# Moving the first expert's input matmuls into run four, and the last state sums ahead of the third expert

## The chip, the cores and the metric

The kernel runs on all 8 cores of one Trainium2 chip. Each core takes 4 of the 32 images and runs the same program. The time is the device time of the slowest core, in microseconds (us); lower is better.

## What is computed

The reference is one block of a vision tower: a token step with attention over 4x4 pixel windows, a state-space stage (two passes, forward and backward, over two sequences of 256 tokens per half) and a mixture of 16 experts. The change touches the seam between the last two. What stands on both sides of it, cut to what matters:

```python
def step(h, t):                       # state space, one step per token
    dA = jnp.exp(dtt[..., None] * A)
    h = h * dA + dtt[..., None] * Bt[:, :, None, :] * xt[..., None]
    y = jnp.einsum('bhpn,bhn->bhp', h, Ct)
...
y = ys.transpose(1, 0, 2, 3).reshape(Bsz, L, DI_) + xi * D_skip
y = y * jax.nn.silu(z)
return y @ out_w.T + out_b
...
h1 = jnp.einsum('bsd,edh->bseh', x, w1)
h2 = jnp.einsum('bsd,edh->bseh', x, w2)
hidden = jax.nn.silu(h1) * h2
expert_out = jnp.einsum('bseh,eho->bseo', hidden, w3)
return jnp.einsum('bseo,bse->bso', expert_out, dispatch)
```

All experts are computed for every token; `dispatch` holds two weights other than zero per token.

## The kernel before

A core holds its tokens as 128 partitions (two halves of 64 channels) by 512 columns, in two column groups j = 0 and 1 of 256. The state-space stage is four runs r = 0 to 3 (forward and backward, for j = 0 and 1). Each run has 16 chunks k of 128x512, taken in pairs, so chunk n = 16r + k goes from 0 to 63. For each chunk TensorE (PE) spreads the input over the partitions (`spread_dx`, L842, "the spread") into PSUM bank n mod 4; VectorE (DVE) multiplies by B (`inject`, L1309) and scans (`scan`, L1317); GpSimd (POOL) multiplies by C (`times_c`, L1254); and TensorE sums the states (`sum_states`, L885, matmul L890) into a y bank, four chunks m = 0 to 3 making a quad, each chunk with its own 32 output partitions. The last two chunks of a run, 62 and 63 in run four, are scanned and multiplied one by one (`PIECES`, L46).

When the last quad of run four is summed, DVE gates it (`gated`, L1325), PE projects it (`project_out`, L902), DVE adds it to h (`add_backward`, L1331), and a layer norm for j = 1 follows: `centre` (L816), ScalarE's (ACT) square (L1065), `variance` (L822), root, scale. The tokens of j = 0 are finished earlier, inside run four, and are copied by ACT (`copy_tokens`, L1152).

The expert stage is 32 steps, n = 16j + e. `expert_in` (L921, matmul L935) makes h1 and h2 in two PSUM banks; ACT applies silu to h1 (`silu_hidden`, L1167); POOL multiplies it by the dispatch weights (`weigh_act`, L1268); DVE multiplies by h2 (`gate_hidden`, L1406); and PE multiplies by w3 and accumulates (`expert_out`, L943), which stands three experts behind the input (`LAG`, L53). A step is one instruction on ACT, POOL and DVE. In the trace each float32 matmul of PE has two records, so an expert's input is 4, and four state sums are 8.

The order on every engine is written out by hand. Tables (`PE_AT`, L50; `PE_LAST`, L75; and their like for the other engines) say behind which pair k of a run, or behind which expert e, an extra step is issued. Engines meet through semaphores; S("scan") counts chunks scanned, S("ch") chunks multiplied by C, S("h1_act") and S("hidden") experts past silu and past gating. PSUM has 8 banks: 0 to 3 hold the chunks, 4 and 5 the two y banks, 6 and 7 small results. In run four banks 6 and 7 are last used by the norm of j = 0 (L768 to L771).

Of the kernel before, what the change touches and what calls it, by code (L numbers as in the profile page):

```python
# [21 lines left out]
ALU = mybir.AluOpType  # L22
ACT = mybir.ActivationFunctionType
# [12 lines left out]
EXPERTS, HID = 16, 128  # L36
# [7 lines left out]
LANDINGS, DECAYS, STATES, HIDDENS, ACTS = 8, 8, 16, 4, 4  # L44
# [6 lines left out]
    {"skip": 0, "xi": 0, "dtp": 1, "b": 2, "c": 2, "conv": 3},  # L51
    {"skip": 1, "out": 0, "variance": 0, "xi": 1, "dtp": 2, "b": 3, "c": 3},
    {"skip": 1, "out": 0, "variance": 0, "xi": 1, "dtp": 2, "b": 3, "c": 3},  # L53
    {"skip": 1, "out": 0, "centre": 1, "variance": 1, "gate": 2, "turn": 4},
]
ACT_AT = [
    {"square": 1, "root": 1, "silu": 2, "softplus": 3, "parts": 5},
# [17 lines left out]
PE_LAST = {"states": 1, "out": 2, "centre": 3, "variance": 3, "gate": 5, "turn": 9}  # L75
# [24 lines left out]
class Core:  # L100
# [46 lines left out]
    def take(self, words, dtype=F32):  # L147

        at, self.used = self.used, self.used + words
        assert self.used <= self.arena_words, self.used  # L150
        view = self.arena[:, at:at + words]
        return view if dtype == F32 else view.bitcast(dtype)
# [571 lines left out]
class Tower:  # L724
# [2 lines left out]


    def __init__(self, core):
        take = core.take  # L730
        self.landing = take(LANDINGS * WIDE)
        later = [take(WIDE) for _ in range(4)]
        later_rows = take(4 * WIDE // 2, BF16)
        self.conv, self.gate = take(COLS), take(WIDE)
        self.square = [take(T) for _ in range(2)]
        self.rstd = [take(T) for _ in range(2)]
        self.xi, self.zs, self.bm, self.cm = ([take(WIDE)] for _ in range(4))
        self.soft, self.dt, self.dx, self.rest = (take(WIDE) for _ in range(4))
        self.parts = [take(WIDE // 2, BF16) for _ in range(3)]
        self.rows = [take(4 * WIDE // 2, BF16)]  # L740
        self.decay = take(DECAYS * WIDE)
        for pair, tile in zip((self.xi, self.zs, self.bm, self.cm), later):
            pair.append(tile)
        self.rows.append(later_rows)
        self.state = take(STATES * WIDE)
        self.tokens = [take(WIDE) for _ in range(2)]
        self.first, self.second = (take(PICKS * EXPERTS) for _ in range(2))
        self.top, self.pick, self.second_top, self.gap = (take(PICKS) for _ in range(4))
        self.dispatch = take(PICKS * EXPERTS)
        self.turned = [take(T) for _ in range(2)]  # L750
        self.act_h = [take(WIDE) for _ in range(ACTS)]
        self.hidden = [take(WIDE) for _ in range(HIDDENS)]
        self.taps = [take(128) for _ in range(3)]
        self.dx_bank = core.bank(0, 4)
        self.dt_rows = [core.nc.dram_tensor(f"dt_rows{r}", (DI, WIDE), F32).ap() for r in range(len(RUNS))]
        self.y_bank = [core.bank(b) for b in (4, 5)]
        self.low_bank = core.bank(6)
        self.high_bank = core.bank(7)
        self.z_bank = [self.y_bank[1]] + [self.high_bank] * 3
        self.b_bank = [self.y_bank[0]] + [self.high_bank] * 3  # L760
        self.h1_bank = [core.bank(b) for b in (0, 1)]
        self.h2_bank = [core.bank(b) for b in (6, 7, 2, 3)]
        self.d_rows = [core.nc.dram_tensor(f"d_rows{j}", (EXPERTS, WIDE), F32).ap() for j in range(2)]

    def norm_banks(self, i):


        if i in (0, 1, 5):  # L768
            bank = {0: self.y_bank[0], 1: self.high_bank, 5: self.y_bank[1]}[i]
            return bank[:, 0:T], bank[:, T:2 * T]  # L770
        return self.low_bank[:, 0:T], self.high_bank[:, 0:T]  # L771
# [31 lines left out]
def tower_tensor(pe, core, t, S):  # L803
# [3 lines left out]
    def centre(i):  # L807

        j = i % 2
        if i < 2:  # L810
            pe.wait_ge(core.sem("h_out"), j + 1)
        if i == 0:
            pe.wait_ge(core.sem("s_scaled"), STEPS)
        if i >= 4:
            pe.wait_ge(S("h_out"), j + 1)
        pe.matmul(t.norm_banks(i)[0], p("center"), half(h, j), start=True, stop=True).then_inc(S("centred"), 1)  # L816
# [96 lines left out]
    def turn_dispatch(j):  # L913
        if j == 0:
            pe.wait_ge(core.weights_in, 48)
        pe.wait_ge(S("dispatch"), j + 1)
        for i in range(T // 128):
            mm = pe.transpose(t.route_banks(j)[1][:, 128 * i:128 * i + 128], t.dispatch[:, 32 * i:32 * i + 32], core.ident[:, :])
        mm.then_inc(S("turned"), 1)

    def expert_in(j, e):  # L921

        n = EXPERTS * j + e
        if e == 0:
            pe.wait_ge(S("tokens"), 4 * j + 4)
        if n == 0:
            pe.wait_ge(core.weights_in, 48)
        if n in (0, 2):
            pe.wait_ge(S("scan"), SP * 4 - 2 + n)
        for which, bank, name, used in ((0, t.h1_bank, "h1_mm", "h1_act"), (1, t.h2_bank, "h2_mm", "hidden")):  # L930
            if n >= len(bank):
                pe.wait_ge(S(used), n - len(bank) + 1)
        for which, bank, name in ((0, t.h1_bank, "h1_mm"), (1, t.h2_bank, "h2_mm")):
            side = slice(64 * which, 64 * which + 64)
            pe.matmul(bank[n % len(bank)], core.w_raw[side, e * HID:(e + 1) * HID], t.tokens[j][side, :], start=True, stop=True)              .then_inc(S(name), 1)  # L935

    def expert_out(n):
        j, e = divmod(n, EXPERTS)
# [26 lines left out]
    def rest():  # L965
        project_in(0, "z")
        centre(1)
        variance(1)
        for r in range(4):
            at = PE_AT[r]  # L970
            if r > 0:
                sum_states(r - 1, 3, 0, 1)
                sum_states(r - 1, 3, 2, 2)
                sum_states(r - 1, 3, 3, 3)
            for k in range(PAIRS):
                if k + 2 < PAIRS:
                    spread_dx(r, k + 2)
                elif r < 3:
                    spread_dx(r + 1, k + 2 - PAIRS)
                if k == at["skip"]:  # L980
                    skip(r)
                if k in (2, 4, 6):
                    sum_states(r, k // 2 - 1)
                if k == at.get("out"):
                    project_out(r - 1)
                if k == at.get("centre"):
                    centre(4)
                if k == at.get("variance"):
                    variance(r + 1)
                if k == at.get("gate"):  # L990
                    gate_logits(0)
                if k == at.get("turn"):
                    turn_dispatch(0)
                if k == at.get("xi"):
                    project_in(r + 1, "xi")
                    project_in(r + 1, "z")
                for name in ("dtp", "b", "c"):
                    if k == at.get(name):
                        project_xi(r + 1, name)
                if k == at.get("conv"):  # L1000
                    convolve()
        for e in range(EXPERTS):
            expert_in(0, e)
            if e == PE_LAST["states"]:
                sum_states(3, 3, 0, 1)
                sum_states(3, 3, 2, 2)
            if e == PE_LAST["states"] + 1:
                sum_states(3, 3, 3, 3)
            if e >= LAG:
                expert_out(e - LAG)  # L1010
            if e == PE_LAST["out"]:
                project_out(3)
            if e == PE_LAST["centre"]:
                centre(5)
            if e == PE_LAST["variance"]:
                variance(5)
            if e == PE_LAST["gate"]:
                gate_logits(1)
            if e == PE_LAST["turn"]:
                turn_dispatch(1)  # L1020
        for e in range(EXPERTS):
            expert_in(1, e)
            expert_out(EXPERTS + e - LAG)
        for n in range(2 * EXPERTS - LAG, 2 * EXPERTS):
            expert_out(n)
# [29 lines left out]
def tower_scalar(act, core, t, S):  # L1055
# [107 lines left out]
    def silu_hidden(n):  # L1163
        act.wait_ge(S("h1_mm"), n + 1)
        if n >= ACTS:
            act.wait_ge(S("hidden"), n - ACTS + 1)
        act.activation(t.act_h[n % ACTS], t.h1_bank[n % 2], ACT.Silu).then_inc(S("h1_act"), 1)  # L1167

    def split(r):

# [116 lines left out]
def tower_vector(dve, core, t, S):  # L1287
# [113 lines left out]
    def gate_hidden(n):  # L1401
        dve.wait_ge(S("h2_mm"), n + 1)
        dve.wait_ge(S("act_d"), n + 1)
        if n >= HIDDENS:
            dve.wait_ge(S("expert_mm"), n - HIDDENS + 1)
        dve.tensor_tensor(t.hidden[n % HIDDENS], t.h2_bank[n % 4], t.act_h[n % ACTS], ALU.mult).then_inc(S("hidden"), 1)  # L1406

    def add_experts(j):
        dve.wait_ge(S("expert_mm"), EXPERTS * (j + 1))
# [239 lines left out]
```

## Time and profile before

| | us |
|---|---|
| median of 3 runs | 279.23 |
| lowest, highest | 277.54, 285.47 |
| the profiled execution | 278.14 |
| span of its slowest core (core 0) | 276.3 |
| spans of its other cores | 270.0 to 272.7 |

The span runs from the first to the last instruction of a core, so 278.14 is 1.8 above the span of core 0: what lies around the span. The trace below is of core 0 where no other core is named, and its times count from the start of that core's span.

### The profile page before, as it was taken

What the parts mean: (1) busy time and instruction counts of PE and PEld (TensorE: products, weight loads), DVE (VectorE), ACT (ScalarE), POOL (GpSimd) and SP (SyncE); (2) the same over time, 40 slices, a digit from 0 to 9 for tenths busy, and PEclk for the clock granted to TensorE, in tenths of its full rate; (3) what the DMA queues carried; (4) which work ended last, traced back from release to release, by engine and by line L of the source; (5) the groups of instructions that cost most, each with busy time, mean ns of one, the idle gap of its engine ahead of it and who ended that gap; (6) DMA issues with size and microseconds to landing.
All of it is one profiled execution on the core that took longest, in us unless ns stands there. A gap on an engine that the chain in (4) does not pass through costs nothing.

```text
span 276.3 us, 2682 instructions; the slowest of 8 cores (270.0 to 276.3 us)
## 1 busy us (share of the span) xinstructions
PE 209.7 (76%) x806; PEld 72.0 (26%) x810; DVE 200.0 (72%) x222; ACT 145.6 (53%) x224; POOL 156.4 (57%) x99
## 2 busy tenths in 40 slices
PE   0899989888466876579549884778069899999991
PEld 0534343224113421114102320113002233233320
DVE  0436597796486999999988999999997457444441
ACT  1374761168843697956963697445601185333330
POOL 0007433504140479977399639976368457777771
PEclk9999988999857999597957997597755999999999
DMA  6999200000059745897079924996004824554400
GB/s 120 305 289 317 114 0 0 1 0 4 35 155 223 174 106 151 154 246 163 26 175 203 233 68 108 212 238 147 0 5 132 249 78 156 157 168 164 141 0 20
DMA packets 12146, 36.18 MB, mean 131 GB/s; under 512 B 1348, under 2 KB 3684, under 8 KB 11876
## 3 DMA queue, kind: packets, MB, share of 16 engines
q1 hardware_dynamic: 12132, 36.01, 49.6%
q8 instruction: 6, 0.10, 0.2%
q14 instruction: 8, 0.07, 0.1%
HBM read 33.06 MB, written 1.38 MB: 125 GB/s over the span
## 4 chain that ended last, share of the span: by engine, by line
PE 35%; DVE 26%; issue 10%; POOL 8%; ACT 5%; POOLq 1%; DVEq 0%; ACTq 0%
PE psum L935 12%; DVE arena L1317 9%; PE psum L943 6%; DVE psum L1309 6%; PE psum L639 4%; POOL arena L1254 3%; PE psum L890 3%; PE psum L857 3%; DVE arena L471 2%; DVE arena L479 2%; PE psum L585 1%; PE psum L832 1%; ACT arena L1138 1%; PE psum L883 1%; POOL arena L1042 1%
## 5 line engine op out<-in xcount | busy, mean ns | idle before, releaser
L1254 POOL TENSOR_TENSOR arena<-arena 128x1024 f32<-128x1024 f32 (+1 forms) x36 | 75.6, 2116 | 35.2 <-DVE arena L1317 33.5
L1317 DVE TENSOR_TENSOR_SCAN arena<-arena,psum 128x1024 f32<-128x1024 f32 (+1 forms) x36 | 73.3, 2045 | 3.7 <-DVE psum L1309 1.6
L1138 ACT ACTIVATE arena<-arena,neg_a 128x510 f32<-128x510 f32 x64 | 41.8, 709 | 19.9 <-DMA arena<-dt_rows 19.5
L1268 POOL TENSOR_TENSOR arena<-arena 128x512 f32<-128x512 f32 x32 | 40.4, 1268 | 16.0 <-ACT arena L1167 16.0
L1309 DVE TENSOR_TENSOR psum<-psum,arena 128x1024 f32<-128x1024 f32 x32 | 38.7, 1211 | 3.2 <-PE psum L857 2.5
L1406 DVE TENSOR_TENSOR arena<-psum,arena 128x512 f32<-128x512 f32 x32 | 21.9, 689 | 25.0 <-POOL arena L1268 24.3
L935 PE MATMUL psum<-arena,w_raw 64*128 64x512 f32 x128 | 37.7, 670 | 0.0
L1167 ACT ACTIVATE arena<-psum 128x512 f32<-128x512 f32 x32 | 19.0, 597 | 34.8 <-PE psum L935 34.8
L890 PE MATMUL psum<-arena,pack 128*32 128x512 f32 x128 | 26.3, 799 | 8.8 <-POOL arena L1254 8.8
L861 PE MATMUL psum<-arena,rsel 96*128 96x512 bf16 x48 | 16.6, 431 | 17.1 <-DVE arena L1317 17.1
L857 PE MATMUL psum<-arena,psel 128*128 128x512 bf16 x44 | 15.2, 499 | 10.1 <-POOL arena L1050 4.1
L943 PE MATMUL psum<-arena,w 128*64 128x256 f32 x128 | 20.7, 404 | 1.4 <-DVE arena L1406 1.4
L639 PE MATMUL psum<-arena,wv_folded 128*128 128x512 f32 x32 | 18.2, 704 | 1.1 <-DMA arena<-in_xin 1.1
L237 POOL TENSOR_TENSOR arena<-arena 128x2048 f32<-128x2048 f32 x1 | 4.6, 4564 | 21.6 <-DMA arena<-in_xin 21.6
L639 PE MATMUL psum<-arena,wk_folded 128*128 128x512 f32 x32 | 16.6, 661 | 0.2 <-DVE arena L454 0.2
L250 POOL TENSOR_TENSOR arena<-arena 128x1024 f32<-128x1024 f32 x2 | 4.7, 2360 | 18.6 <-ACT arena L318 18.6
L840 PE MATMUL psum<-arena,pack 128*128 128x512 f32 x24 | 13.3, 657 | 2.1 <-ACT arena L1081 1.4
L935 PEld LDWEIGHTS psum<-arena,w_raw 64*128 64x128 f32 x128 | 10.2, 193 | 14.4 <-issue 13.4
L258 POOL TENSOR_TENSOR arena<-arena 128x512 f32<-128x512 f32 x5 | 6.7, 1349 | 12.1 <-DVE arena L471 12.0
L277 ACT ACTIVATE arena<-arena 128x1024 f32<-128x1024 f32 x8 | 8.4, 1051 | 9.1 <-DMA arena<-in_xin 7.8
L314 ACT ACTIVATE arena<-psum 128x1024 f32<-128x1024 f32 x8 | 8.1, 1016 | 9.6 <-PE psum L639 9.6
L943 PEld LDWEIGHTS psum<-arena,w 128*64 128x64 f32 x128 | 6.4, 134 | 24.5 <-DVE arena L1406 20.6
(166 smaller groups left out, 286.3 us busy)
## 6 DMA issues: line engine op xcount, KB each, us to landing
arena<-dt_rows SPq DMA_DIRECT2D x32, 512.0 KB, 7.4
arena<-d_rows SPq DMA_DIRECT2D x14, 512.0 KB, 3.7
arena<-in_xin SPq DMA_DIRECT2D x8, 512.0 KB, 12.1
arena<-arena SPq DMA_DIRECT2D x12, 128.0 KB, 5.3
pack<-in_params SPq DMA_DIRECT2D x1, 1178.0 KB, 17.8
w_raw<-in_wmoe SPq DMA_DIRECT2D x1, 1024.0 KB, 19.2
dt_rows<-arena SPq DMA_DIRECT2D x4, 256.0 KB, 2.0
arena<-d_rows SPq DMA_DIRECT2D x4, 256.0 KB, 4.1
```

Source lines behind the costliest of these rows:

```text
L639: mm = pe.matmul(dst[:, b * BANK:(b + 1) * BANK], weights, source[:, b * BANK:(b + 1) * BANK], start=True, stop=True)
L857: mm = pe.matmul(wide(t.dx_bank, n, 1), core.psel[:, 128 * k:128 * k + 128], t.parts[part], start=(part == 0), stop=(part == 2))
L890: mm = pe.matmul(t.y_bank[r % 2][32 * m:32 * m + 32, :], p("ysel", 32 * j, 32), wide(t.state, 4 * quad + m, 1), start=False, stop=(j == 3))
L935: pe.matmul(bank[n % len(bank)], core.w_raw[side, e * HID:(e + 1) * HID], t.tokens[j][side, :], start=True, stop=True) .then_inc(S(name), 1)
L943: mm = pe.matmul(t.y_bank[j][64 * q:64 * q + 64, 0:T], core.w3[:, 64 * e:64 * e + 64], t.hidden[n % HIDDENS][:, q * T:(q + 1) * T], start= ...
L1138: act.activation(by_seq(wide(t.decay, n, 1))[:, :, 1:T], by_seq(wide(t.landing, n, 1))[:, :, 1:T], ACT.Exp, scale=core.neg_a[:, at:at + 1] ...
L1167: act.activation(t.act_h[n % ACTS], t.h1_bank[n % 2], ACT.Silu).then_inc(S("h1_act"), 1)
L1254: pool.tensor_tensor(part, part, t.cm[r % 2].unsqueeze(1).to_broadcast([128, w, WIDE]), ALU.mult).then_inc(S("ch"), w)
L1268: pool.tensor_tensor(part, part, wide(t.landing, n, 1), ALU.mult).then_inc(S("act_d"), 1)
L1309: dve.tensor_tensor(pair, pair, t.bm[r % 2].unsqueeze(1).to_broadcast([128, 2, WIDE]), ALU.mult).then_inc(S("inject"), 2)
L1317: dve.tensor_tensor_scan(wide(t.state, n, w), wide(t.decay, n, w), wide(t.dx_bank, n, w), 0.0, ALU.mult, ALU.add)\
L1406: dve.tensor_tensor(t.hidden[n % HIDDENS], t.h2_bank[n % 4], t.act_h[n % ACTS], ALU.mult).then_inc(S("hidden"), 1)
```

## The change

It does three things on PE, and renames banks for that; no instruction is added or removed.

1. The input of expert 0 is issued in run four, behind the last spread (behind pair k = 5), instead of behind the last pair of the run. It writes banks 7 (h1) and 6 (h2) instead of 0 and 6, so it waits no longer for S("scan").
2. Expert 1 writes banks 0 and 2 and waits for 63 chunks scanned (before: 1 and 7, and no wait of its own). Expert 2 writes 1 and 3 and waits for 64. From expert 3 on the h1 banks alternate between 0 and 1, the h2 banks go 6, 7, 2, 3. Expert 3 now waits for one hidden.
3. The last state sum (chunk m = 3, S("ch") of 64) is issued right behind the other three, behind expert 1's input, and not behind expert 2's.

```diff
-    {"skip": 1, "out": 0, "centre": 1, "variance": 1, "gate": 2, "turn": 4},
+    {"skip": 1, "out": 0, "centre": 1, "variance": 1, "gate": 2, "turn": 4, "expert": 5},
...
-        self.h1_bank = [core.bank(b) for b in (0, 1)]
-        self.h2_bank = [core.bank(b) for b in (6, 7, 2, 3)]
...
+    def h1_bank(self, n):
+
+        return self.high_bank if n == 0 else self.core.bank((n - 1) % 2)
+
+    def h2_bank(self, n):
+
+        return self.core.bank((6, 2, 3)[n] if n < 3 else (6, 7, 2, 3)[(n - 3) % 4])
...
-        if n in (0, 2):
+        if n in (1, 2):
             pe.wait_ge(S("scan"), SP * 4 - 2 + n)
-        for which, bank, name, used in ((0, t.h1_bank, "h1_mm", "h1_act"), (1, t.h2_bank, "h2_mm", "hidden")):
-            if n >= len(bank):
-                pe.wait_ge(S(used), n - len(bank) + 1)
...
+        if n >= 3:
+            pe.wait_ge(S("h1_act"), n - 1)
+        if n == 3:
+            pe.wait_ge(S("hidden"), 1)
+        if n >= 5:
+            pe.wait_ge(S("hidden"), n - 3)
...
+                if k == at.get("expert"):
+                    expert_in(0, 0)
...
         for e in range(EXPERTS):
-            expert_in(0, e)
+            if e > 0:
+                expert_in(0, e)
             if e == PE_LAST["states"]:
                 sum_states(3, 3, 0, 1)
                 sum_states(3, 3, 2, 2)
-            if e == PE_LAST["states"] + 1:
                 sum_states(3, 3, 3, 3)
```

The order of TensorE from the last spread of run four (L861) to the projection of its output (L902), as it was; L935 are expert inputs (two matmuls each), L890 state sums:

```order
L861 MATMUL psum<-arena,rsel 128x512 [waits tower_scan] x2
L890 MATMUL psum<-arena,pack 32x512 [waits tower_ch]
L890 MATMUL psum<-arena,pack 32x512 x3
L935 MATMUL psum<-arena,w_raw 128x512 [waits tower_scan,weights_in,tower_tokens]
L935 MATMUL psum<-arena,w_raw 128x512 x3
L890 MATMUL psum<-arena,pack 32x512 [waits tower_ch]
L890 MATMUL psum<-arena,pack 32x512
L890 MATMUL psum<-arena,pack 32x512 [waits tower_ch]
L935 MATMUL psum<-arena,w_raw 128x512 [waits tower_h1_act,tower_scan]
L935 MATMUL psum<-arena,w_raw 128x512
L890 MATMUL psum<-arena,pack 32x512 [waits tower_ch]
L902 MATMUL psum<-arena,pack 64x256 [waits tower_gated]
```

The same stretch of TensorE in the changed kernel, whose lines are L867 for the spread, L896 for the sums, L944 for expert inputs and L908 for the projection:

```order
L867 MATMUL psum<-arena,rsel 128x512 [waits tower_scan] x2
L944 MATMUL psum<-arena,w_raw 128x512 [waits weights_in,tower_tokens]
L944 MATMUL psum<-arena,w_raw 128x512
L896 MATMUL psum<-arena,pack 32x512 [waits tower_ch]
L896 MATMUL psum<-arena,pack 32x512 x3
L944 MATMUL psum<-arena,w_raw 128x512 [waits tower_scan]
L944 MATMUL psum<-arena,w_raw 128x512
L896 MATMUL psum<-arena,pack 32x512 [waits tower_ch]
L896 MATMUL psum<-arena,pack 32x512
L896 MATMUL psum<-arena,pack 32x512 [waits tower_ch] x2
L944 MATMUL psum<-arena,w_raw 128x512 [waits tower_scan]
L944 MATMUL psum<-arena,w_raw 128x512
```

One expert input has gone from behind the third quad's sums to ahead of them; the next one stands alone there and has a wait for the scan; the fourth chunk's sum has joined the other three ahead of expert 2's input. The order on the other engines is as it was.

## Rows read from the trace of the kernel before

**Rows 1.** The page: the span, and the granted clock of TensorE in 40 slices.
```profile
span 276.3 us, 2682 instructions; the slowest of 8 cores (270.0 to 276.3 us)
...
PEclk9999988999857999597957997597755999999999
```
**Rows 2.** The chain that ended last, inside the expert stage: start, us, what.
```profile
240.76 1.06 PE psum L935 x4
241.82 0.58 PE psum L943 x4
242.40 1.06 PE psum L935 x4
```
**Rows 3.** Timeline of PE, core 0: start, us, what, times, [idle before <- releaser].
```profile
205.16 1.03 PE L861 MATMUL psum<-arena,rsel 96*128 96x512 bf16 x2 [1.01 <-DVE arena L1317]
207.64 1.94 PE L890 MATMUL psum<-arena,pack 128*32 128x512 f32 x8 [1.45 <-POOL arena L1254]
209.51 3.79 PE L935 MATMUL psum<-arena,w_raw 64*128 64x512 f32 x8
213.22 1.31 PE L890 MATMUL psum<-arena,pack 128*32 128x512 f32 x6
214.46 1.13 PE L935 MATMUL psum<-arena,w_raw 64*128 64x512 f32 x4
215.52 1.04 PE L890 MATMUL psum<-arena,pack 128*32 128x512 f32 x2
217.35 0.65 PE L902 MATMUL psum<-arena,pack 128*64 128x256 f32 x4 [0.78 <-DVE arena L1325]
...
219.57 0.70 PE L816 MATMUL psum<-h,pack 128*128 128x256 f32 x2
220.75 0.70 PE L822 MATMUL psum<-arena,pack 128*128 128x256 f32 x2 [0.47 <-ACT arena L1065]
```
**Rows 4.** Timeline of ACT, core 0.
```profile
198.49 1.72 ACT L1152 ACTIVATE arena<-x_norm 64x256 f32<-64x256 f32 x4
...
215.62 0.60 ACT L1167 ACTIVATE arena<-psum 128x512 f32<-128x512 f32 x1 [1.70 <-PE psum L935]
220.31 0.39 ACT L1065 ACTIVATE arena<-psum 128x256 f32<-128x256 f32 x1 [4.09 <-PE psum L816]
```
**Rows 5.** Timeline of DVE, core 0: the last two scans, then the gate and hidden 0.
```profile
209.94 1.22 DVE L1317 TENSOR_TENSOR_SCAN arena<-arena,psum 128x512 f32<-128x512 f32 x1
...
211.08 1.19 DVE L1317 TENSOR_TENSOR_SCAN arena<-arena,psum 128x512 f32<-128x512 f32 x1
...
216.60 0.69 DVE L1325 TENSOR_TENSOR arena<-psum,arena 128x512 f32<-128x512 f32 x1 [4.33 <-PE psum L890]
217.21 0.68 DVE L1406 TENSOR_TENSOR arena<-psum,arena 128x512 f32<-128x512 f32 x1
```
**Rows 6.** Timeline of POOL, core 0.
```profile
211.24 2.48 POOL L1254 TENSOR_TENSOR arena<-arena 128x512 f32<-128x512 f32 x2
213.69 2.49 POOL L1268 TENSOR_TENSOR arena<-arena 128x512 f32<-128x512 f32 x2
...
221.32 1.27 POOL L1268 TENSOR_TENSOR arena<-arena 128x512 f32<-128x512 f32 x1 [3.70 <-ACT arena L1167]
```
**Rows 7.** Stages of core 0: window, us, busy (x) of PE, PEld, DVE, ACT, POOL, PEclk, DMA.
```profile
212.00:213.00 1.00, 1.00 (x4) 0.00 (x0) 0.27 (x1) 0.21 (x1) 1.00 (x2) 0.50 0.03 10
213.00:214.00 1.00, 1.00 (x8) 0.19 (x6) 0.00 (x0) 0.60 (x1) 1.00 (x2) 0.61 0.89 365
```
**Rows 8.** Core 5: the timeline of PE, then two stages.
```profile
203.99 1.94 PE L890 MATMUL psum<-arena,pack 128*32 128x512 f32 x8 [1.45 <-POOL arena L1254]
205.85 3.21 PE L935 MATMUL psum<-arena,w_raw 64*128 64x512 f32 x8
...
207.00:208.00 1.00, 1.00 (x6) 0.49 (x4) 1.00 (x2) 0.04 (x1) 0.96 (x2) 0.50 0.31 119
208.00:209.00 1.00, 1.00 (x5) 0.07 (x3) 0.62 (x1) 0.56 (x1) 1.00 (x2) 0.82 0.00 0
```

More of the change, by code:

```diff
@@ L729, in __init__ @@
     def __init__(self, core):
-        take = core.take
+        take, self.core = core.take, core
         self.landing = take(LANDINGS * WIDE)
@@ L927, in expert_in @@
             pe.wait_ge(core.weights_in, 48)
-        if n in (0, 2):
+        if n in (1, 2):
             pe.wait_ge(S("scan"), SP * 4 - 2 + n)
-        for which, bank, name, used in ((0, t.h1_bank, "h1_mm", "h1_act"), (1, t.h2_bank, "h2_mm", "hidden")):
-            if n >= len(bank):
-                pe.wait_ge(S(used), n - len(bank) + 1)
-        for which, bank, name in ((0, t.h1_bank, "h1_mm"), (1, t.h2_bank, "h2_mm")):
+        if n >= 3:
[4 more added lines that the diff above has]
+            pe.wait_ge(S("hidden"), n - 3)
+        for which, bank, name in ((0, t.h1_bank(n), "h1_mm"), (1, t.h2_bank(n), "h2_mm")):
             side = slice(64 * which, 64 * which + 64)
-            pe.matmul(bank[n % len(bank)], core.w_raw[side, e * HID:(e + 1) * HID], t.tokens[j][side, :], start=True, stop=True)              .then_inc(S(name), 1)
+            pe.matmul(bank, core.w_raw[side, e * HID:(e + 1) * HID], t.tokens[j][side, :], start=True, stop=True)\
+              .then_inc(S(name), 1)
     def expert_out(n):
@@ L1166, in silu_hidden @@
             act.wait_ge(S("hidden"), n - ACTS + 1)
-        act.activation(t.act_h[n % ACTS], t.h1_bank[n % 2], ACT.Silu).then_inc(S("h1_act"), 1)
+        act.activation(t.act_h[n % ACTS], t.h1_bank(n), ACT.Silu).then_inc(S("h1_act"), 1)
     def split(r):
@@ L1405, in gate_hidden @@
             dve.wait_ge(S("expert_mm"), n - HIDDENS + 1)
-        dve.tensor_tensor(t.hidden[n % HIDDENS], t.h2_bank[n % 4], t.act_h[n % ACTS], ALU.mult).then_inc(S("hidden"), 1)
+        dve.tensor_tensor(t.hidden[n % HIDDENS], t.h2_bank(n), t.act_h[n % ACTS], ALU.mult).then_inc(S("hidden"), 1)
     def add_experts(j):
```

## The prediction

> **What bounds the kernel now.** I read the page first, then the chain of waits, and then the timelines of the engines around the seam that the change touches. The last quarter of the span is the expert stage, and there the chain is TensorE alone: an expert input of 1.06 us and an expert output of 0.58 us take turns, one expert every 1.64 us, with no idle time between them [rows 2]. In that stage a microsecond that TensorE gains ahead of the first experts is a microsecond of the end, as long as nothing else becomes late. So the question is how early TensorE gets through the seam, and the place to measure it is the start of the output projection of run four (L902 at 217.35), or of the centring behind it (L816 at 219.57). From there on the order and the waits are nearly the same in both kernels, and a shift at 217.35 travels to the end.
>
> In the seam TensorE does this [rows 3]: the last spread until 206.19; idle 1.45 until POOL releases the third quad's sums at 207.64; the inputs of experts 0 and 1 from 209.51; three state sums from 213.22; the input of expert 2 from 214.46; the fourth state sum from 215.52, ending at 216.56; idle 0.78 while DVE gates; the projection at 217.35. The reader is to see two holes, 1.45 and 0.78, and that the expert inputs fill what would be a third one: DVE finishes chunk 62 only at 211.16 and chunk 63 at 212.27 [rows 5], and POOL is done with chunk 63 at 213.72 [rows 6].
>
> The same work has two prices. Two expert inputs take 3.71 us from 209.51 to 213.22, 1.86 each; later one takes 1.06 [rows 2, 3]. The granted clock says why: 0.50 (1.2 GHz) in 212 to 213, 0.61 on average in 213 to 214 [rows 7], so it returned to full (2.4 GHz) near 213.8, after TensorE had been busy without a gap since 207.64. On core 5 TensorE was busy from 203.99 and the clock was back within 208 to 209, at about 208.4 by its mean of 0.82 [rows 8]. The return came 6.2 us after the start of the busy stretch on the one and 4.4 us on the other. The page's clock row falls and rises like this all through the span [rows 1].
>
> **Part 1: expert 0's input into the first hole.** What it waits for is there: the tokens were copied by 200.21 [rows 4]. It starts at 206.19, takes 1.86 at the low clock and ends at 208.05. The hole is 1.45 long, so the third quad's sums start 0.4 late and end at 209.9. Nobody needs them then; the next thing TensorE may do comes at 211.2. This costs nothing. ACT can make silu of expert 0 about 3 us earlier, but POOL comes to it only after its last multiplication by C, at 213.69 as before [rows 6], so nothing on that side gets earlier. No DMA is issued or moved.
>
> **Part 2: expert 1's input waits for chunk 62.** This wait is new, and all of TensorE's queue stands behind it. The scan ends at 211.16 [rows 5], so it runs from 211.2 to 213.05 at the low clock. Between 209.9 and 211.2 there is a new hole of 1.3 us. Before, experts 0 and 1 were done at 213.22; the input that left paid 1.86, and 1.7 of it is given back here (0.4 of it as lateness, 1.3 as hole). Parts 1 and 2 together gain 0.17.
>
> **Part 3: the fourth sum beside the other three.** Around the rise of the clock three sums take 1.24 from start to next start, and then the lone fourth 1.04 at full clock, hardly less than three; four issued together take 1.94 at the low clock [rows 3]. The chunks have separate output partitions and run side by side. A lone sum at the low clock is not in the trace; it lies between 1.04 x 1.75 = 1.82, by the ratio of 1.86 to 1.06 of the expert inputs, and 1.94, and I take 1.86. The first three start at 213.05, the fourth when POOL delivers it at 213.75. At the low clock it ends at 213.75 + 1.86, about 215.6, and at full clock at 213.75 + 1.04 = 214.8. Before it was 216.56. The gate on DVE (0.69) follows, ends by 216.35, and is hidden behind expert 2's input, which before was ahead of the last sum. So the second hole, 0.78, closes. Hidden 0 follows on DVE (0.68) and ends by 217.0; expert 3's new wait for it comes behind the projection, at 217.6 in the sum below, so it costs nothing, with 0.6 to spare.
>
> **The clock decides the sum.** With the clock back at 213.8 as now: sums done 214.8, expert 2's input until 215.9, projection at 215.9 against 217.35, a gain of 1.45. But the new hole interrupts the busy stretch. If the return counts from the new start at 211.2, with the delays of the two cores, it comes between 215.6 and 217.4; I take the middle, 216.5. Then the sums end at 215.6, expert 2's input starts at 215.5 and has half its work at the low clock (0.93) and half at full (0.53), and the projection starts at 217.0. The gain is 0.35. With the early end, 215.6, it is 216.6 and a gain of 0.75; with the late end, 217.4, the projection starts at 217.4 and loses 0.05.
>
> The Trainium skill (TensorE: Matmul & The Clock Gate, "What's actually happening") says that the throttled state is the default and that activity releases it. By that rule the hole at 210 puts the release off, as in my sum; without it the sum would be 1.45. This trace agrees in that each return on cores 0 and 5 came inside an unbroken busy stretch [rows 3, 7, 8].
>
> Behind the projection: ACT's silu of expert 2 comes later than before (215.62 in rows 4), by up to 2 us at the low clock, and POOL's third weighing with it. POOL sat idle 3.70 until 221.32 there [rows 6], because silu 3 stands behind the square at 220.31 [rows 4], so this is covered; if that cover were gone it would delay expert 2's hidden, which PE's output of expert 2 takes only behind the input of expert 5. Centre, variance and the rest move with the projection.
>
> **The sum** is made against the profiled execution: 278.14 - 0.17 (parts 1 and 2) - 0.18 (rest, part 3 after the late clock) = 278.14 - 0.35, about 277.8. That execution lies between the lowest run (277.54) and the median (279.23). The phase of the clock is new in each execution, so single runs will differ by about the width of 215.6 to 217.4.
>
> **Rivals.** (a) The clock returns as early as before, near 213.8. For it: the hole is only 1.3 long, and expert 0's input closes the one before 207.64, so that TensorE is busy from 205.16 to 209.9 on end. On core 5 4.4 us of that kind sufficed, so the return could even come before the hole. Against it: core 0 needed 6.2. Time 278.14 - 1.45 = 276.7.
> (b) Slower: the return comes later than the projection. Place: expert 2's input, projection, expert 3's input, expert 0's output before 219.57. The price is that of the low clock, 0.8 for an expert input (1.86 - 1.06) and by the same ratio 0.45 for each of the projection and the output (1.75 x 0.58 - 0.58 = 0.44). It starts from 217.4, and all of it gives 0.05 + 0.45 + 0.8 + 0.45 = 1.75, so 279.9. It decides from a return at about 217.5 on. For it: TensorE would then also wait for the gate, which is the kind of gap that puts the return off. Against: in the sum it is busy from 211.2 on without a gap.
> (c) The change does nothing at this seam that lasts: the gain at 217.35 is eaten by the square and variance round trip (0.47 idle at 220.75) or by a late hidden, and the time is 278.1. The routing of j = 1 hangs on the same chain and moves with it, which speaks against that.
>
> **How the numbers follow.** Forecast 0.55, (a) 0.2, (b) 0.15, (c) 0.1. Mine spans 277.4 to 278.2 by the bounds of the clock (gains of 0.75 to -0.05). (a) and (b) reach from 276.7 to 279.9; the three runs of before lie 1.7 apart between the lower two, which widens the range to 276.0 to 280.4. A measurement can tell about 2% from no change, 5.6 us; no case reaches it, so within 2% gets 0.95, faster 0.03 and slower 0.02 for what I have not thought of.
>
> **What would show it.** In the profile of the changed kernel expert 0's input starts at about 206.2 counted as here, 2.5 before the end of the scan that it used to wait for; the third quad's sums start up to 0.4 behind POOL; TensorE idles 1 to 1.7 us for DVE's scan ahead of expert 1's input; the four sums are one group of 8; the idle 0.78 ahead of the projection is gone; the granted clock is still 0.50 at 214 and full by 217.5. From the start of the third quad's sums to the projection before took 9.71; I expect 9.4 after counting POOL's release as the start. I am wrong if the clock is full at 213, if the projection waits for DVE, or if TensorE idles within the expert stage behind it.

## The result, and the profile after

The changed kernel takes 276.54 us (median of 20 runs, 274.32 to 278.48); the kernel before, run 20 times, 277.81. The ratio is 0.995, 95% interval 0.993 to 0.997: a real gain, 1.3 us, and far inside 2%. The forecast was 277.8, range 276.0 to 280.4. The direction and the range held; the gain was forecast as 0.35 and is more than three times that, close to rival (a), whose 1.45 was given 0.2.

The first line of the page after; core 7 is the slowest there:

```profile
span 275.9 us, 2685 instructions; the slowest of 8 cores (269.9 to 275.9 us)
```

The timeline of TensorE (PE) over the stretch of [rows 3]. The spread is now L867, the sums L896, expert inputs L944, the projection L908, centring L822:

```profile
206.48 1.03 PE L867 MATMUL psum<-arena,rsel 96*128 96x512 bf16 x2 [1.02 <-DVE arena L1329]
207.44 2.08 PE L944 MATMUL psum<-arena,w_raw 64*128 64x512 f32 x4
209.45 1.74 PE L896 MATMUL psum<-arena,pack 128*32 128x512 f32 x8
212.53 1.13 PE L944 MATMUL psum<-arena,w_raw 64*128 64x512 f32 x4 [1.34 <-DVE arena L1329]
213.59 1.33 PE L896 MATMUL psum<-arena,pack 128*32 128x512 f32 x6
215.11 1.04 PE L896 MATMUL psum<-arena,pack 128*32 128x512 f32 x2 [0.18 <-POOL arena L1266]
216.08 1.13 PE L944 MATMUL psum<-arena,w_raw 64*128 64x512 f32 x4
217.14 0.65 PE L908 MATMUL psum<-arena,pack 128*64 128x256 f32 x4
...
219.37 0.70 PE L822 MATMUL psum<-h,pack 128*128 128x256 f32 x2
```

Spans of different cores start their seams at different times, so I count from the start of the last spread to the start of the centring and call it the seam. Before it was 219.57 - 205.16 = 14.41 on core 0 [rows 3]; now it is 219.37 - 206.48 = 12.89. Read on all eight cores of each execution in the same way, it was 13.60 to 14.52, mean 14.02, and is 12.88 to 12.90. The mean falls by 1.13; the measured gain is 1.3, by its interval 0.8 to 1.9. From the centring to the end of the span there are 56.5 to 56.7 us in both kernels, so nothing behind the seam gives the gain back or adds to it.

Two stages of core 7, with the clock in the eighth number, against 0.50 and 0.61 in [rows 7]:

```profile
210.00:211.00 1.00, 1.00 (x8) 0.00 (x0) 1.00 (x2) 0.15 (x1) 0.82 (x1) 0.56 0.96 250
211.00:212.00 1.00, 0.19 (x4) 0.00 (x0) 0.90 (x2) 0.00 (x0) 1.00 (x1) 1.00 0.60 215
```

The clock is at its full level from about 210.9, 4.4 us behind the spread, before the hole that ends at 212.53, and it stays there through the hole. In windows of 1 us or less on the eight cores it returned 3.7 to 5.3 us behind the spread; before, 6.9 to 8.8. Expert 1's input takes 1.06 from start to next start on all eight, not 1.86. On six cores the clock was back before the hole; on cores 0 and 2 it came back inside it, while TensorE was idle. Two stages of core 0, whose last spread starts at 201.17 and whose hole lasts from 206.08 to 207.23:

```profile
206.00:206.40 0.40, 0.08 (x4) 0.00 (x0) 0.40 (x1) 0.00 (x0) 0.40 (x1) 0.50 0.52 200
206.40:207.00 0.60, 0.00 (x0) 0.00 (x0) 0.60 (x1) 0.00 (x0) 0.60 (x1) 0.98 0.12 44
```

The chain that ended last, in the same stretch:

```profile
213.78 1.28 POOL arena L1266
215.06 0.04 issue
215.11 1.04 PE psum L896 x2
216.15 1.06 PE psum L944 x4
217.21 0.58 PE psum L908 x4
```

This is new. The chain passes from POOL's last product by C to the fourth sum. TensorE now waits 0.18 for it on this core, and 0.18 or 0.19 on every other, so the seam has a floor set by POOL, and all cores agree on 12.89 where before each had its own value. Whether a late clock would move this floor is what e1 asks.

### The profile page after: what moved, and what is told of

Same layout as the page of the kernel before. It is cut to its first block, busy times and chain, and to the rows that moved or that the text cites. A ratio compares the mean times of both kernels' runs of the same rounds, so it can differ in the third digit from the quotient of the medians.

```text
span 275.9 us, 2685 instructions; the slowest of 8 cores (269.9 to 275.9 us)
## 1 busy us (share of the span) xinstructions
PE 210.2 (76%) x810; PEld 71.9 (26%) x810; DVE 200.3 (73%) x222; ACT 145.5 (53%) x224; POOL 156.4 (57%) x99
## 4 chain that ended last, share of the span: by engine, by line
DVE 30%; PE 27%; issue 13%; POOL 6%; ACT 4%; DMA 3%; POOLq 1%; DVEq 0%; SPq 0%; ACTq 0%
DVE arena L1329 11%; PE psum L944 10%; DVE psum L1321 8%; PE psum L953 6%; PE psum L639 4%; POOL arena L1266 3%; DMA arena<-dt_rows 3%; DVE arena L471 2%; DVE arena L479 2%; PE psum L585 1%; PE psum L828 1%; PE psum L863 1%; ACT arena L1150 1%; POOL arena L253 1%; PE psum L896 1%
## 5 line engine op out<-in xcount | busy, mean ns | idle before, releaser
L944 PE MATMUL psum<-arena,w_raw 64*128 64x512 f32 x128 | 37.1, 656 | 1.3 <-DVE arena L1329 1.3
L896 PE MATMUL psum<-arena,pack 128*32 128x512 f32 x128 | 26.0, 781 | 7.8 <-POOL arena L1266 7.8
L867 PE MATMUL psum<-arena,rsel 96*128 96x512 bf16 x48 | 17.0, 440 | 16.8 <-DVE arena L1329 16.7
L863 PE MATMUL psum<-arena,psel 128*128 128x512 bf16 x48 | 16.7, 505 | 8.5 <-POOL arena L1062 3.3
L944 PEld LDWEIGHTS psum<-arena,w_raw 64*128 64x128 f32 x128 | 9.8, 188 | 15.2 <-issue 11.3
```

The source lines that it names most:

```text
L863: mm = pe.matmul(wide(t.dx_bank, n, 1), core.psel[:, 128 * k:128 * k + 128], t.parts[part], start=(part == 0), stop=(part == 2))
L896: mm = pe.matmul(t.y_bank[r % 2][32 * m:32 * m + 32, :], p("ysel", 32 * j, 32), wide(t.state, 4 * quad + m, 1), start=False, stop=(j == 3))
L944: pe.matmul(bank, core.w_raw[side, e * HID:(e + 1) * HID], t.tokens[j][side, :], start=True, stop=True)\
```

## The experiments

The order theory says that the gain is the fourth sum's new place; the clock theory, that it is the clock's early return through expert 0's input. None of the kernels leaves work out; e3 does unused work besides. Seams are the shortest and the longest of eight cores, found as above.

| kernel | seam, us | clock full, us behind the spread | median, us | ratio to before, 95% |
|---|---|---|---|---|
| before | 13.60 to 14.52 | 6.9 to 8.8 | | |
| after | 12.88 to 12.90 | 3.7 to 5.3 | 276.54 | 0.995 (0.993 to 0.997) |
| e1, sums joined alone | 12.87 to 12.89 | 6.6 to 8.5 | 276.69 | 0.995 (0.991 to 0.998) |
| e2, early input alone | 13.59 to 13.60 | 3.7 to 5.4 | 277.72 | 0.996 (0.993 to 1.000) |
| e3, filler in the hole | 13.49 to 13.50 | 3.6 to 5.4 | 278.18 | 0.998 (0.995 to 1.001) |
| e4, banks exchanged | 12.88 to 12.89 | 3.8 to 4.9 | 277.01 | 0.996 (0.993 to 1.000) |
| e5, hole without filler | 14.22 to 15.23 | 10.1 to 12.2 | 278.47 | 1.001 (0.998 to 1.004) |
| e6, input a pair earlier | 13.12 to 13.59 | back, then lost | 279.06 | 1.002 (0.999 to 1.006) |
| e7, one input more ahead | 11.89 to 11.91 | 4.1 to 5.8 | 276.27 | 0.993 (0.990 to 0.996) |
| e8, e7 with input 0 late | 12.16 to 13.69 | 5.5 to 8.7 | 277.67 | 0.999 (0.995 to 1.002) |

Medians of different jobs do not share their runs of before (277.81 to 278.62), so they are compared by the ratio; the seams are finer than either.

**e1_join_only.** The kernel before, with the last sum beside the others:

```diff
                 sum_states(3, 3, 2, 2)
-            if e == PE_LAST["states"] + 1:
                 sum_states(3, 3, 3, 3)
```

> The kernel before with the last change alone: the fourth state sum stands beside the other three, expert 0's input stays where it was. The seam is counted from the start of run four's last spread to the start of the centring: 13.60 to 14.52 us on the cores of before, 12.88 to 12.90 on those of after. Clock theory (the gain is that expert 0's input fills the hole and brings the clock back before expert 1): the clock still returns only 6.9 to 8.7 us behind the spread here, and the seam stays within 0.3 of before on every core. Order theory (the gain is that the lone fourth sum and the idle time ahead of the projection go): about 0.75 less on every core, so 12.9 where the clock is early and up to 13.6 where it is late; time about 0.85 us below before, two thirds of the gain.

The timeline of TensorE on core 1 of e1:

```profile
204.36 1.04 PE L861 MATMUL psum<-arena,rsel 96*128 96x512 bf16 x2 [1.01 <-DVE arena L1316]
206.84 1.94 PE L890 MATMUL psum<-arena,pack 128*32 128x512 f32 x8 [1.44 <-POOL arena L1253]
208.71 3.78 PE L935 MATMUL psum<-arena,w_raw 64*128 64x512 f32 x8
212.42 1.61 PE L890 MATMUL psum<-arena,pack 128*32 128x512 f32 x8
213.96 1.13 PE L935 MATMUL psum<-arena,w_raw 64*128 64x512 f32 x4
215.02 0.65 PE L902 MATMUL psum<-arena,pack 128*64 128x256 f32 x4
...
217.24 0.70 PE L816 MATMUL psum<-h,pack 128*128 128x256 f32 x2
```

Two stages of the same core, with the clock's return at about 212.8:

```profile
212.00:213.00 1.00, 1.00 (x6) 0.21 (x7) 0.00 (x0) 0.48 (x1) 1.00 (x2) 0.58 0.69 156
213.00:214.00 1.00, 1.00 (x10) 0.16 (x4) 0.00 (x0) 0.12 (x1) 1.00 (x1) 1.00 1.20 336
```

POOL's last product by C on the same core (the last of these three), and what TensorE did from 213.50 to 213.51, one record of which is the start of the fourth sum at 212.99:

```profile
208.06 4.87 POOL L1253 TENSOR_TENSOR arena<-arena 128x1024 f32<-128x1024 f32 x3 [1.27 <-DVE arena L1316]
212.99 1.04 PE L890 MATMUL psum<-arena,pack 128*32 128x512 f32 x5
```

The clock is as late as in before, both expert inputs run at the low level (3.71 together), and the seam is 12.88 all the same. The fourth sum starts at 212.99, 8.63 behind the spread as in after, as soon as POOL is done at 212.93, since the first three, from 212.42 on, run beside it. The reader is to see that four sums take 1.54 from start to next start, where before three and the lone fourth took 1.24 and 1.04 plus 0.78 idle [rows 3]. One line of the change is thus the whole gain. The order theory was right about the cause and too cautious about the size (it had up to 13.6 for a late clock, and two thirds of the gain).

**e2_early_only.** The changed kernel with that line put back, so the early input and the banks alone.

```diff
                 sum_states(3, 3, 2, 2)
+            if e == PE_LAST["states"] + 1:
                 sum_states(3, 3, 3, 3)
```

> The changed kernel with its last part undone: expert 0's input stands in run four, the fourth sum again behind expert 2's input. Clock theory: the clock is full before expert 1's input on all cores, and the seam is within 0.3 of after's 12.89, time as after. Order theory: the fourth sum starts behind expert 2's input at 9.4 us from the spread, the gate at 10.4, the projection at 11.2 with 0.78 idle ahead of it, seam 13.4 to 13.5 on every core whatever its clock's phase; time 0.5 us below before.

The timeline of TensorE on core 5 of e2:

```profile
213.33 1.13 PE L944 MATMUL psum<-arena,w_raw 64*128 64x512 f32 x4
214.38 1.05 PE L896 MATMUL psum<-arena,pack 128*32 128x512 f32 x2
216.21 0.65 PE L908 MATMUL psum<-arena,pack 128*64 128x256 f32 x4 [0.78 <-DVE arena L1338]
```

The clock is full well before (the input of expert 2 takes 1.05), and yet the lone sum and the idle 0.78 are there. The seam is 13.60 on every core, 0.1 more than expected: all cores now stand where the best core of before stood. The early clock takes away the spread over cores, 0.42 on average, and no more.

**e3_filler.** The kernel before, with an unused expert input in the hole (`"fill": 5`, behind the last spread). Expert 0's input also waits for the two counts of `filled`, which are there long before:

```diff
+    def fill_hole():
+
+        pe.wait_ge(S("tokens"), 4)
+        pe.wait_ge(core.weights_in, 48)
+        for which, bank in ((0, t.high_bank), (1, t.low_bank)):
+            side = slice(64 * which, 64 * which + 64)
+            pe.matmul(bank, core.w_raw[side, 0:HID], t.tokens[0][side, :], start=True, stop=True)\
+              .then_inc(S("filled"), 1)
...
+                if k == at.get("fill"):
+                    fill_hole()
```

> The kernel before with an extra, unused expert input (two matmuls into banks 7 and 6) in the hole behind the last spread of run four; everything else stands where it stood. It has more work and computes the same. If it is the busy stretch from the spread on that brings the clock back: the clock is full 3.4 to 5.2 us behind the spread on all cores as in after, the inputs of experts 0 and 1 take 2.1 us together and not 3.2 to 3.8, and the seam falls to 13.4 to 13.5 on all cores, 0.5 us below before on average. If the clock's early return in after has another cause: clock as before, seam as before or up to 0.5 longer.

The timeline of TensorE on core 7 of e3, where L944 is the filler and L936 the inputs of experts 0 and 1:

```profile
205.15 1.03 PE L861 MATMUL psum<-arena,rsel 96*128 96x512 bf16 x2 [1.01 <-DVE arena L1329]
206.11 2.08 PE L944 MATMUL psum<-arena,w_raw 64*128 64x512 f32 x4
208.12 1.94 PE L890 MATMUL psum<-arena,pack 128*32 128x512 f32 x8
209.99 2.07 PE L936 MATMUL psum<-arena,w_raw 64*128 64x512 f32 x8
```

One stage of the same core, with the clock's return at about 210.2:

```profile
210.00:211.00 1.00, 1.00 (x8) 0.55 (x6) 1.00 (x1) 0.00 (x0) 1.00 (x1) 0.91 0.77 111
```

The filler is thrown away, and the two inputs take 2.07 together, where before they took 3.79 [rows 3]. The seam is 0.1 to 1.0 shorter with more work. So it is the filling of the first hole that brings the clock back early; in after, expert 0's input does this by the way. The time alone would not have shown it (0.998, interval over 1).

**e4_banks.** The changed kernel with banks 1 and 2 exchanged for the experts, so expert 1's input need not wait for chunk 62:

```diff
-        return self.high_bank if n == 0 else self.core.bank((n - 1) % 2)
+        return self.high_bank if n == 0 else self.core.bank((0, 2)[(n - 1) % 2])
...
-        return self.core.bank((6, 2, 3)[n] if n < 3 else (6, 7, 2, 3)[(n - 3) % 4])
+        return self.core.bank((6, 1, 3)[n] if n < 3 else (6, 7, 1, 3)[(n - 3) % 4])
...
-            pe.wait_ge(S("scan"), SP * 4 - 2 + n)
+            pe.wait_ge(S("scan"), SP * 4 - 4 + 2 * n)
```

> The changed kernel with banks 1 and 2 exchanged for the experts, so that expert 1's input takes banks 0 and 1 and waits for 62 chunks scanned, not 63. The idle time of 1.15 to 1.70 us ahead of expert 1's input goes. If TensorE's hole is what the change still pays: about 1.2 us less, seam 11.7. If POOL's product for chunk 63 sets the fourth sum (0.18 idle ahead of it in after): the fourth sum starts 8.6 us behind the spread as in after, the idle time only moves ahead of the sums, seam 12.89 and time unchanged within 0.2%.

The timeline of TensorE on core 3 of e4, whose last spread starts at 208.23:

```profile
212.88 1.13 PE L944 MATMUL psum<-arena,w_raw 64*128 64x512 f32 x4
214.34 1.05 PE L896 MATMUL psum<-arena,pack 128*32 128x512 f32 x4 [0.32 <-POOL arena L1266]
215.63 1.05 PE L896 MATMUL psum<-arena,pack 128*32 128x512 f32 x2 [0.25 <-POOL arena L1266]
216.85 1.05 PE L896 MATMUL psum<-arena,pack 128*32 128x512 f32 x2 [0.17 <-POOL arena L1266]
```

The hole ahead of expert 1's input is gone and has become three waits for POOL; the fourth sum starts 8.62 behind the spread, as in after (215.11 - 206.48 = 8.63). On cores 0 and 5 the first of the three waits is too short to show. The floor is POOL's, and the change's new hole costs nothing.

**e5_hole.** e1 with both first inputs waiting for 63 chunks: a hole ahead of them like the one that the prediction counted with. It differs from the prediction's case in that the first hole is open too, and that two inputs stand behind the second.

```diff
-            pe.wait_ge(S("scan"), SP * 4 - 2 + n)
+            pe.wait_ge(S("scan"), SP * 4 - 1 + n // 2)
```

> The kernel before with the four sums joined, as in e1, and expert 0's input waiting for 63 chunks scanned, not 62: the hole that the prediction feared, ahead of experts 0 and 1, with nothing in the hole before it. If a hole of 1.5 us in the busy stretch puts the clock's return off, as the prediction had it: both inputs and the sums at 0.50, the clock full only 9.4 us or more behind the spread, seam 13.8 to 14.6 by the phase of the clock. If the return does not care for such a hole: clock full 7 to 9 us behind the spread as in e1, inputs from 6.05 to 9.2, seam 13.3 to 13.6.

The timeline of TensorE on core 0 of e5, whose last spread starts at 204.04:

```profile
206.52 1.94 PE L890 MATMUL psum<-arena,pack 128*32 128x512 f32 x8 [1.45 <-POOL arena L1253]
210.19 3.79 PE L935 MATMUL psum<-arena,w_raw 64*128 64x512 f32 x8 [1.73 <-DVE arena L1316]
213.90 1.93 PE L890 MATMUL psum<-arena,pack 128*32 128x512 f32 x8
```

Two stages of the same core, with the clock's return:

```profile
215.00:216.00 1.00, 1.00 (x6) 0.24 (x4) 0.10 (x1) 0.00 (x0) 0.98 (x1) 0.50 0.63 33
216.00:217.00 1.00, 1.00 (x4) 0.27 (x4) 1.00 (x2) 0.00 (x0) 0.00 (x0) 0.87 0.54 106
```

A hole of 1.73 with the clock still low does put the return off, to 10.1 to 12.2 behind the spread, and the seam to 14.22 to 15.23, longer than I expected (13.8 to 14.6). So a hole can put the return off as the prediction had it, where the first hole is open. With the first hole filled, as in the changed kernel, it did not.

**e6_turn_side.** The changed kernel with `"expert": 4`: expert 0's input ahead of the last spread.

> The changed kernel with expert 0's input one pair earlier, behind the turn of the dispatch weights and ahead of the last spread. The last spread starts about 0.9 late, which DVE's scan covers, and two holes are left ahead of expert 1's input, not one. If the clock, once back, outlasts such holes: full before expert 1's input on all cores, projection and centring set by POOL's last product, so counted from POOL's product of the third quad as in after, time as after within 0.3%. If the two holes keep it low: expert 1's input at 1.9 us, seam longer by 0.3 to 0.8.

The timeline of TensorE on core 1 of e6, then one stage of it:

```profile
209.01 0.76 PE L867 MATMUL psum<-arena,rsel 96*128 96x512 bf16 x2
210.57 1.06 PE L896 MATMUL psum<-arena,pack 128*32 128x512 f32 x8 [0.79 <-POOL arena L1266]
214.14 2.08 PE L944 MATMUL psum<-arena,w_raw 64*128 64x512 f32 x4 [2.51 <-DVE arena L1329]
216.15 2.48 PE L896 MATMUL psum<-arena,pack 128*32 128x512 f32 x8
```

```profile
212.00:213.00 1.00, 0.00 (x0) 0.00 (x0) 0.90 (x2) 0.00 (x0) 1.00 (x1) 0.89 0.59 63
```

The clock is back early (the third quad's sums take 1.06, not 1.94) and falls within the hole of 2.51, at about 212.8, so expert 1's input costs 2.0 again. It fell in this hole on every core but core 5; there expert 1's input still took 1.06, and the clock fell 0.3 us into the sums behind it. The time is no better than before: moving the same matmuls by one pair gives the whole gain back. I had expected the time to stay; the second theory had the direction and the size (the seam is 0.2 to 0.7 longer, and the spread itself 0.9 later against POOL).

**e7_ahead.** As floor and TensorE's queue are now known, one more input can stand ahead of POOL's last product. To e4's banks (h2 of expert 3 on bank 7, which only silu 0 must have left) comes another order. Against e4, cut:

```diff
-PE_LAST = {"states": 1, "out": 2, "centre": 3, "variance": 3, "gate": 5, "turn": 9}
+PE_LAST = {"states": 1, "out": 3, "centre": 3, "variance": 3, "gate": 5, "turn": 9}
...
-        return self.core.bank((6, 1, 3)[n] if n < 3 else (6, 7, 1, 3)[(n - 3) % 4])
+        return self.core.bank((6, 1, 3)[n] if n < 3 else (7, 6, 1, 3)[(n - 3) % 4])
...
-        if n == 3:
-            pe.wait_ge(S("hidden"), 1)
-        if n >= 5:
+        if n >= 4:
             pe.wait_ge(S("hidden"), n - 3)
...
             if e == PE_LAST["states"]:
                 sum_states(3, 3, 0, 1)
+            if e == PE_LAST["states"] + 1:
                 sum_states(3, 3, 2, 2)
                 sum_states(3, 3, 3, 3)
+            if e == PE_LAST["out"]:
+                project_out(3)
             if e >= LAG:
                 expert_out(e - LAG)
-            if e == PE_LAST["out"]:
-                project_out(3)
```

> The changed kernel with expert 1 on banks 0 and 1 (wait for 62 chunks, as in e4), expert 2 on banks 2 and 3, expert 3's h2 on bank 7 so that it waits for no hidden, and the order: expert 1, sums 0 and 1, expert 2, sums 2 and 3, expert 3, projection, output 0, centring. One expert input more stands ahead of POOL's last product, in time in which e4's TensorE was idle. If the seam's floor is POOL's last product with one input and one output behind it: the fourth sum still starts at 8.6 us, the projection at 10.7, and the centring starts behind one output alone, seam 11.8 to 11.9, 1.0 us less than after; time 275.5 where after has 276.5. If the expert stage behind it is held by ACT, POOL or DVE rather than by TensorE, the gain comes back as idle time of TensorE behind the centring and the time stays as after.

The timeline of TensorE on core 4 of e7, from expert 1's input on; the last spread starts at 204.46:

```profile
209.30 1.13 PE L942 MATMUL psum<-arena,w_raw 64*128 64x512 f32 x4
210.56 1.05 PE L896 MATMUL psum<-arena,pack 128*32 128x512 f32 x4
211.62 1.13 PE L942 MATMUL psum<-arena,w_raw 64*128 64x512 f32 x4
212.68 1.44 PE L896 MATMUL psum<-arena,pack 128*32 128x512 f32 x4
214.05 1.13 PE L942 MATMUL psum<-arena,w_raw 64*128 64x512 f32 x4
215.11 0.65 PE L908 MATMUL psum<-arena,pack 128*64 128x256 f32 x4
```

The inputs of experts 1, 2 and 3 stand between the sums, with 0.2 of idle time at most on this core (up to 0.47 on others, ahead of the first sums), and the seam is 11.89. Behind it there are again 56.5 to 56.6 us, so nothing gives the gain back. Repeated beside the changed kernel on one chip:

> The changed kernel again, beside e8 and e10 on one chip. Seam 12.89 on all cores; time 0.5% below before.

> The kernel of e7 again, beside e9. Seam 11.90 on all cores, so 1.0 us below e9 in the median if TensorE is what bounds all of the expert stage; the same as e9 if something behind the seam gives it back.

e9 has 277.01 us and 0.994 (0.991 to 0.998), seam 12.89 to 12.90; e10, run only 5 times, has 276.09 us and 0.992 (0.989 to 0.995), seam 11.90 to 11.91. The medians differ by 0.9, the seams by 0.99. The intervals of the two ratios overlap, so the times alone do not separate the two kernels; the seams do, on all sixteen cores. It has the shortest seam of this study.

**e8_ahead_late.** e7 with expert 0's input back at its old place.

> The kernel of e7 with expert 0's input back at its old place, behind the third quad's sums. If expert 0's early input is what lets a further input stand ahead of POOL's last product: the inputs of experts 0 and 1 end 8.2 us behind the spread at the low clock, sums 0 and 1 at about 9.2, expert 2's input at 10.3, sums 2 and 3 at 11.3, expert 3's at 12.4, projection and centring: seam 13.0 to 14.0, by the phase of the clock, 1.1 to 2.1 more than e7. If the place of expert 0's input does not matter here either, as it does not between e1 and after: seam 11.9 as in e7.

The timeline of TensorE on core 6 of e8, whose last spread starts at 205.91:

```profile
210.26 3.70 PE L942 MATMUL psum<-arena,w_raw 64*128 64x512 f32 x8
213.89 1.05 PE L896 MATMUL psum<-arena,pack 128*32 128x512 f32 x4
```

Experts 0 and 1 take 3.7 at the low clock, sums 0 and 1 start at 8.0 behind the spread and not at 6.1, and the seam is 13.30. The eight cores have 12.16 to 13.69; the 12.16 is the one core whose clock was back at 5.5. So the early input, worth nothing beside the joined sums (e1), is worth 0.3 to 1.8 of seam once the time that it leaves is used.

## Why the prediction came out as it did

- *Where the gain is measured.* "A shift at 217.35 travels to the end": right. From the centring on all kernels have 56.5 to 56.7 us.
- *Part 1.* The input starts 0.96 behind the spread's start and puts the third quad's sums off by 0.49 (2.97 behind the spread, before 2.48; forecast 0.4). No one waits for them: right.
- *Part 2.* A hole was forecast, 1.3 long; it is 1.15 to 1.70. That expert 1's input behind it runs at the low clock was wrong: 1.06, not 1.86. That the hole costs anything was wrong too; e4 takes it away and gains nothing.
- *Part 3.* "The fourth [starts] when POOL delivers it" and "the second hole, 0.78, closes": right, and this is the whole gain. It was sized as 0.18, because of the step that follows; by itself it takes 1.14 off the mean seam (e1, 14.02 to 12.88).
- *"The clock decides the sum"*: this step failed, twice over. The return was counted from the new start at 211.2, with the delays of two cores. The busy stretch had begun at the spread, since expert 0's input had closed the first hole; on all eight cores the return came 3.7 to 5.3 us behind the spread, before the second hole or, on two cores, inside it, and always ahead of expert 1's input. I had written this sequence down as rival (a), even "before the hole", and weighed it down by one core's 6.2 us. And even with the return as late as before, e1 has the same 12.88: a sum bounded by POOL has room for the clock. The early return is worth 0.4 us where the fourth sum stands alone (e2), and nothing beside the joined sums.
- *The signs.* The prediction named "the clock is full at 213" as a sign of being wrong. 213 is 7.8 us behind the spread, and the clock was full there on every core. From POOL's release of the third quad's sums to the projection 9.4 was expected, 9.71 before; it is 8.2 (10.66 - 2.48 behind the spread).
- *The range.* The measured 276.54 lies outside the 277.4 to 278.2 that the mechanism spanned. It lies in the stated range because that was widened for rival (a) and for the scatter of the runs, so the range held by its width and not by its reasoning.
- *Rival (a)* was priced at 1.45 for the profiled core 0; that core's seam went from 14.41 to 12.89, 1.52. Its condition, a return as early as before and no earlier, is what e1 has; in after the clock came earlier still, without further gain. The measured median moved by 1.27, between the 1.52 of core 0 and the mean of 1.13. *Rival (b)* was not met. Its order was not run with an open first hole; the nearest case is e5, whose returns, 10.1 to 12.2 us behind the spread, end just short of the 12.3 (217.5) from which that rival decides. *Rival (c)* fell with the 56.5 us.
- *The covers* held: POOL idles 1.86 ahead of its fourth weighing where it had 3.70, and expert 3's wait for a hidden costs nothing, as TensorE has no idle time there.

The Trainium skill (TensorE: Matmul & The Clock Gate, "What's actually happening") says that the window over which activity is watched is free-running and does not reset when a kernel starts. The traces agree in that the eight cores of one execution, with one order of work, have returns up to 2 us apart (before, 6.9 to 8.8; e5, 10.1 to 12.2). The Trainium skill (TensorEngine Tiling (Array Packing), "Key Properties") says that tiles work independently and can run in parallel. The trace agrees: at full clock four sums together take 1.06 (e6), and a single one takes 1.04 to 1.05 (after, e4).

## What to carry to other kernels

Find what ends last at a seam before pricing the clock there: here one sum that needed POOL's last product had been put behind work that could wait, and moving it alone was worth all of the gain. Work moved into an earlier hole paid here only where the time that it leaves was spent on something that was ready (e7 against e8, after against e1). And where the clock is low, a filled hole ahead can be worth more than the work in it, while the same work one step earlier can lose it again (e3, e6).

## What was unexpected of the hardware

TensorE's clock was full at the end of a hole of 1.15 to 1.70 us on all cores of the changed kernel: on six it stayed full through the hole, on two it rose inside it, with nothing running. In e6, whose hole was 2.5 us with another of 0.5 to 1.1 ahead of it, it fell on seven cores in the hole and on the eighth in the work behind it. At the low level a hole of 1.73 ahead of the inputs goes with a return 3.5 to 3.7 us later (e5 against e1, 10.1 and 12.2 against 6.6 and 8.5), far more than its own length. I had treated the two cases as one.
